# Four transformer layers on 8 cores: mask rows loaded into one partition, fewer and larger early loads, scans that read PSUM, first biases added to x on Pool

**Trace summary.** How to read it: one execution, slowest core, us unless ns; L and a number is a source line. 1 busy time by engine, 2 the same in 40 slices (tenths; PEclk the granted TensorE clock), 3 DMA queues, 4 the chain that set the end, 5 groups by cost and what they waited for, 6 DMA issues and landing times.

```text
span 193.2 us, 4141 instructions; the slowest of 8 cores (188.8 to 193.2 us)
## 1 busy us (share of the span) xinstructions
PE 165.5 (86%) x1604; PEld 132.1 (68%) x1604; DVE 110.4 (57%) x272; ACT 95.0 (49%) x281; POOL 59.4 (31%) x81
## 2 busy tenths in 40 slices
PE   0903999999999998985999999976995699999984
PEld 0801768769797887864889768854783478998652
DVE  6401299861142329396877777888638982115483
ACT  0400269544356254541113665588636875867380
POOL 3004032051511207999930132453136511100000
PEclk9975699999999999999799999999999999999999
DMA  6699389999300000000000000000000000000001
GB/s 173 120 249 331 99 267 281 368 335 409 131 5 3 0 0 0 3 2 0 0 0 3 0 2 3 0 5 0 3 0 0 3 0 3 0 0 3 0 3 56
DMA packets 5205, 13.83 MB, mean 72 GB/s; under 512 B 1761, under 2 KB 3521, under 8 KB 4418
## 3 DMA queue, kind: packets, MB, share of 16 engines
q1 hardware_dynamic: 4306, 12.49, 20.6%
q10 hardware_dynamic: 880, 1.08, 1.8%
HBM read 13.30 MB, written 0.26 MB: 70 GB/s over the span
## 4 chain that ended last, share of the span: by engine, by line
PE 63%; issue 12%; POOL 12%; ACT 7%; DVE 4%; POOLq 0%; DVEq 0%
PE l_banks L590 8%; PE l_banks L606 7%; PE l_banks L399 5%; PE l_banks L506 4%; PE l_banks L766 4%; POOL l_work L1618 3%; PE l_banks L411 3%; ACT l_work L1341 3%; POOL l_work L1616 3%; PE l_banks L427 3%; PE l_banks L526 3%; POOL l_work L1571 2%; PE l_banks L490 2%; POOL l_work L1631 2%; PE l_banks L575 2%
## 5 line engine op out<-in xcount | busy, mean ns | idle before, releaser
L1554 POOL TENSOR_TENSOR l_small<-l_small,scalars 128x1 f32<-128x1 f32 x12 | 6.7, 562 | 36.8 <-DVE l_small L896 36.7
L506 PE MATMUL l_banks<-ident,l_work 128*128 128x128 f32 x80 | 11.7, 279 | 2.7 <-ACT l_work L1341 2.7
L940 DVE TENSOR_REDUCE l_small<-l_work 128x8 f32<-128x512 f32 (+1 forms) x20 | 13.1, 677 | 1.0 <-ACT l_work L1341 1.0
L411 PE MATMUL l_banks<-l_work,w_b 128*128 128x128 f32 x64 | 9.4, 292 | 3.7 <-POOL l_work L1618 3.5
L1372 ACT ACTIVATE l_work<-l_banks,vecs 128x128 f32<-128x128 f32 x32 | 9.7, 367 | 5.7 <-PE l_banks L590 5.6
L506 PEld LDWEIGHTS l_banks<-ident,l_work 128*128 128x128 f32 x80 | 8.9, 141 | 4.8 <-ACT l_work L1341 3.6
L1303 ACT COPY l_work<-l_banks 128x512 f32<-128x512 f32 x18 | 10.5, 608 | 2.7 <-PE l_banks L731 1.8
L1105 DVE TENSOR_TENSOR_SCAN l_work<-l_first,l_work 128x512 f32<-128x512 f32 x8 | 11.6, 1464 | 0.3
L411 PEld LDWEIGHTS l_banks<-l_work,w_b 128*128 128x128 f32 x64 | 8.0, 196 | 4.8 <-POOL l_work L1618 4.5
L399 PE MATMUL l_banks<-l_inT,w_first 128*128 128x256 f32 x16 | 7.3, 636 | 4.7 <-DMA w_first<-in_w_k 4.7
L1618 POOL TENSOR_TENSOR l_work<-l_work,l_xaS 128x256 f32<-128x256 f32 x8 | 7.0, 878 | 12.9 <-DVE l_work L1099 12.6
(11 more groups left out here) (263 smaller groups left out, 424.2 us busy)
## 6 DMA issues: line engine op xcount, KB each, us to landing
w_d<-in_w_d SPq DMA_DIRECT2D x1, 3072.0 KB, 25.7
w_m<-in_w_m SPq DMA_DIRECT2D x2, 1024.0 KB, 11.6
w_c<-in_w_c SPq DMA_DIRECT2D x1, 1792.0 KB, 19.1
w_b<-in_w_b SPq DMA_DIRECT2D x1, 1632.0 KB, 11.4
w_kv<-in_w_kv SPq DMA_DIRECT2D x1, 1024.0 KB, 13.3
consts<-in_consts SPq DMA_DIRECT2D x1, 522.0 KB, 14.0
l_inT<-in_inT SPq DMA_DIRECT2D x2, 256.0 KB, 7.3
w_first<-in_w_k ACTq DMA_DIRECT2D x1, 256.0 KB, 3.8
```

What stands on the lines that cost most here:

```text
L411: ins = pe.matmul(o, w[:, ct, m * P:(m + 1) * P], r, start=(ct == 0), stop=(ct == CT - 1))
L506: ins = pe.transpose(t[:, i * P:(i + 1) * P], L.probs[u][:, i * P:(i + 1) * P], ident[:, :])
L940: v.tensor_reduce(L.den[:, n * u:n * u + n], L.probs[u].rearrange("p (n k) -> p n k", n=n), AX_X, ALU.add).then_inc(L.own_v.sem, L.own_v.up())
```

**Timings so far.**

- time of the profiled execution: 194.99 us
- span of its slowest core (first to last instruction): 193.2 us
- spans of the 8 cores: 188.8 to 193.2 us
- PE busy: 165.5 us (86% of the span)
- DVE, ACT, POOL busy: 110.4, 95.0, 59.4 us
- DMA: 5205 packets, 13.83 MB

**Computes.**

```
l0:  h = [ctx; x] (128 tokens);  q = x Wq + bq;  k, v = h Wkv + bkv        16 heads of 16
     a = softmax(q k / 16, keys of ctx masked) v
     o = a Wo + bo + x;   x = gelu(rmsnorm(o) W1 + b1) W2 + b2 + x
l1:  RWKV-6 block: xa = ln(x); token shift with a low-rank mix; r, k, v, g, decay w
     per head of 8: out = r (u k v' + s);  s = k v' + w s   over 64 steps (a scan)
     x += (groupnorm(out) * silu(g)) Wo;  channel mix: x += sigmoid(.) * (relu(.)^2 Wv)
l2:  self attention (self mask), cross attention on ctx (cross mask), gelu MLP
l3:  cross attention on ln(ctx) (key mask), x += tanh(gate) * (...)
```

**Patch.**

1. `mask0` and `mask3` come as one row into partition 0 of a raw tile that Pool has set to 1 (the value that gives a zero mask) in the other partitions; `share_bf` is 1.0 instead of 1/128, so that the sum over partitions is the one row. Both are issued on ACT's queue, behind a wait on Pool's memsets.
2. Loads merged: x and ctx (`own_in`), ctxT, state, cross mask and columns (`rest_in`), the identity with v0, the gate in `vecs`, `self_mask` in `consts`. o0 moves to SP's queue. SP issues 6 DMAs before m1 where it issued 11.
3. `self_c` is made late, in lane 0's Pool step that waits for `consts` anyway.
4. l0's bias row and value bias are computed once (`pe_bias_rows` group 0, in lane 0 between its q and its masks), ACT copies them, and Pool writes `x_own = x + row` and then `x += row of the MLP`; the matmuls of the biases in both lanes' output rows and MLPs go. Pool clears `bias_rows` first, and the 1-row matmuls become 128-row ones.
5. Scans 0 to 2: DVE multiplies in place in the PSUM bank and scans out of it; the bank is free only after the scan.
6. `ORDER` of all engines and `BUSY` are written anew: 11 fillers at the start, 18 elsewhere, where there were 14 in all.

```
-FIRST = ("k0", "q0", "v0", "o0")
+FIRST = ("k0", "q0", "o0", "v0")
-BIAS = {"self": 1, "cross": 2, "m": 3}
+BIAS = {"l0": 1, "l0m": 2, "self": 3, "cross": 4, "m": 5}
 ORDER = {
     "PE": (
-        "0000001100111111001010001000110111010001000010010110100010111100101011110011001001011101110010101011"
+        "0100100000011111100010010110000110100011001000101110110101010010100101111001100100110011010011010011"
...
     "DVE": (
-        "0001110001000110000111001110111001110000001011111100000110011101100110100011011001010101001010101101"
+        "0001110000101010010010011011100111110000000111111001000110001110110011010011011010010010010110110101"
...
-    "POOL": "001011001000101010000101101111001100110011011000110011",
+    "POOL": "01110010001000011001000100111111001100101011011000110011",
 BUSY = (
     {
-        "l0 probsT 0": 1, "l3 heads": 1, "l3 rows": 4,
+        "start": 11, "l0 v": 1, "l0 normT": 1, "l0 hidden": 1, "cross probsT 1": 1, "cross inv": 1, "l3 heads": 1,
     },
     {
-        "self normT": 2, "cross q": 2, "xT": 3, "l3 probsT 1": 1,
+        "self probsT 0": 2, "self probsT 1": 1, "self inv": 1, "cross scores": 1, "cross probsT 0": 2, "cross rows": 1, "xT": 1, "l3 scores": 1,
+        "l3 probsT 1": 2,
     },
 )
+                self.x_own = flat(self.lora)
@@ PE
             if first:
-                pe.matmul(t[:, C:C + 1], ones_f[0:1, :], eps[0:1, :], start=True, stop=True)
-                pe.wait_ge(sig["x_loaded"].sem, sig["x_loaded"].at())
-            elif tag != "l3":
+                pe.matmul(t[:, C:C + 1], ones_f[:, :], eps, start=True, stop=True)
+            if tag != "l3":
                 pe.wait_ge(sig["bias"].sem, sig["bias"].at(BIAS[tag]))
-            if tag != "l3":
-                pe.matmul(t[:, 0:C], ident[:, :], L.x[:, :], start=True, stop=False)
-            if first:
-                pe.wait_ge(load["rows"].sem, load["rows"].at())
-                pe.wait_ge(load["o0"].sem, load["o0"].at())
-                pe.matmul(t[:, 0:C], ones_f[0:1, :], bias_rows[0:1, 0:C], start=False, stop=False)
-                for k in range(CT):
-                    pe.matmul(t[:, 0:C], vec("bv0", k).to_broadcast([P, P]), w_o[:, k, :], start=False, stop=False)
+                pe.matmul(t[:, 0:C], ident, L.x_own if first else L.x, start=True, stop=False)
...
-            pe.matmul(t[:, 0:C], ident[:, :], L.x[:, :], start=True, stop=False)
-            if tag == "l0":
-                pe.matmul(t[:, 0:C], ones_f[0:1, :], bias_rows[0:1, C:2 * C], start=False, stop=False)
+            pe.wait_ge(L.sig["bias"].sem, L.sig["bias"].at(BIAS["m" if tag == "m" else "l0m"]))
+            pe.matmul(t[:, 0:C], ident, L.x, start=True, stop=False)
...
+            if L.i == 0:
+                pe.wait_ge(load["o0"].sem, load["o0"].at())
+                pe.wait_ge(load["rows"].sem, load["rows"].at())
+                pe_bias_rows(pe, L, 0, ("l0_bo", "l0_b2"), ("bv0", W["l0_o"]), bank=3)
+                yield
             pe.wait_ge(sig["masks"].sem, sig["masks"].at(1))
@@ DVE
-            v.wait_ge(sig["ctx_loaded"].sem, sig["ctx_loaded"].at())
+            v.wait_ge(sig["x_loaded"].sem, sig["x_loaded"].at())
...
-                v.tensor_tensor(L.state[:, i].rearrange("p (e n t) -> p e n t", e=2, t=S), bk.tile(key).rearrange("p (e n t) -> p e n t", e=2, t=S),
-                                L.bk_[:, :, 0:S].unsqueeze(1).to_broadcast([P, 2, MB, S]), ALU.mult).then_inc(bk.taken_sem(key), 1)
+                st = bk.tile(key).rearrange("p (e n t) -> p e n t", e=2, t=S)
+                v.tensor_tensor(st, st, L.bk_[:, :, 0:S].unsqueeze(1).to_broadcast([P, 2, MB, S]), ALU.mult).then_inc(L.own_v.sem, L.own_v.up())
                 if i == 0:
                     v.wait_ge(sig["w_done"].sem, sig["w_done"].at())
-                v.wait_ge(bk.taken_sem(key), bk.taken_at(key))
-                scan(i)
+                v.wait_ge(L.own_v.sem, L.own_v.n)
+                v.tensor_tensor_scan(L.state[:, i], flat(L.wS), bk.tile(key), 0.0, ALU.mult, ALU.add).then_inc(bk.taken_sem(key), 1)
@@ ACT
+            if L.i == 0:
+                s_bias_rows(s, L, 0)
+                yield
...
-            for name in ("k0", "q0", "v0", "o0"):
+            for name in ("k0", "q0"):
                 s.dma_start(wt[name][:, :], a["w_" + name]).then_inc(load[name].sem, 16)
-            s.dma_start(tgate[:, 0:1], a["gate"].partition_broadcast(P)).then_inc(load["gate"].sem, 16)
-            for r in range(2):
-                s.dma_start(self_m[S * r:S * r + S, :], a["self_mask"]).then_inc(load["self_mask"].sem, 16)
+            s.wait_ge(raw_clear.sem, raw_clear.at())
+            for L in lanes:
+                s.dma_start(L.mask0_raw[0:1, :], a["mask0"][L.i]).then_inc(L.sig["mask0_loaded"].sem, 16)
+            s.dma_start(wt["v0"][:, :], a["w_v0"]).then_inc(load["v0"].sem, 16)
+            s.wait_ge(rows_clear.sem, rows_clear.at())
+            s.dma_start(bias_rows[0:1, :], a["rows"]).then_inc(load["rows"].sem, 16)
+            for L in lanes:
+                s.dma_start(L.mask3_raw[0:1, :], a["mask3"][L.i]).then_inc(L.sig["mask3_loaded"].sem, 16)
@@ POOL
+            key = ("bias rows", 0)
+            p.wait_ge(sig["x_loaded"].sem, sig["x_loaded"].at())
+            p.wait_ge(lanes[0].bk.taken_sem(key), lanes[0].bk.taken_at(key))
+            p.tensor_tensor(L.x_own, L.x, bias_row("l0"), ALU.add).then_inc(sig["bias"].sem, 1)
+            p.wait_ge(sig["bias"].sem, sig["bias"].at(BIAS["l0"]))
+            p.tensor_tensor(L.x, L.x, bias_row("l0m"), ALU.add).then_inc(sig["bias"].sem, 1)
+            yield
...
                 p.wait_ge(load["consts"].sem, load["consts"].at())
+                p.tensor_scalar(self_c[:, :], self_m, 10000.0, -10000.0, ALU.mult, ALU.add).then_inc(self_c_ready.sem, 1)
...
+            for L in lanes:
+                p.memset(L.mask0_raw, 1)
+                p.memset(L.mask3_raw, 1)
+            p.drain().then_inc(raw_clear.sem, 1)
+            p.memset(bias_rows[:, :], 0.0).then_inc(rows_clear.sem, 1)
...
-            p.wait_ge(load["self_mask"].sem, load["self_mask"].at())
-            p.tensor_scalar(self_c[:, :], self_m[:, :], 10000.0, -10000.0, ALU.mult, ALU.add).then_inc(self_c_ready.sem, 1)
@@ SP
+            sp.dma_start(flat(lanes[0].inT), a["inT"][0]).then_inc(lanes[0].sig["in_loaded"].sem, 16)
+            sp.dma_start(vecs[:, :], a["vecs"]).then_inc(load["vecs"].sem, 16)
+            sp.dma_start(flat(lanes[1].inT), a["inT"][1]).then_inc(lanes[1].sig["in_loaded"].sem, 16)
+            sp.dma_start(wt["o0"][:, :], a["w_o0"]).then_inc(load["o0"].sem, 16)
             for L in lanes:
...
+                sp.dma_start(L.own_in[:, :], a["own"][L.i]).then_inc(L.sig["x_loaded"].sem, 16)
             for name in ("m1", "m2"):
                 sp.dma_start(wt[name][:, :], a["w_" + name]).then_inc(load[name].sem, 16)
             for L in lanes:
...
+                sp.dma_start(L.rest_in[:, :], a["rest"][L.i]).then_inc(L.sig["rest_loaded"].sem, 16)
```

More of the change, by code:

```diff
@@ L47 @@
 ROWS = ["l0_bo", "l0_b2", "l2_bo", "l2_b2", "l2_bo2"]
-CONSTS = {"same_head": 16, "less_mean": 64, "centre": 128, "spread": 256, "bonus_u": 256, "head_mean": 64, "head_scale": 256, "own_quarter": QUARTERS}
+CONSTS = {"same_head": 16, "less_mean": 64, "centre": 128, "spread": 256, "bonus_u": 256, "head_mean": 64, "head_scale": 256, "own_quarter": QUARTERS, "self_mask": S}
 CONST_AT = {n: sum(list(CONSTS.values())[:i]) for i, n in enumerate(CONSTS)}
@@ L63 @@
 }
-FIRST = ("k0", "q0", "v0", "o0")
-LOADS = {"vecs": 1, "ident": 1, "rows": 1, "consts": 1, "gate": 1, "self_mask": 2,
+FIRST = ("k0", "q0", "o0", "v0")
+LOADS = {"vecs": 1, "rows": 1, "consts": 1,
          "k0": 1, "q0": 1, "v0": 1, "o0": 1, "m1": 1, "m2": 1, "kv": 1, "b": 3, "c": 1, "d": 1}
@@ L266, in bass_four_layers_kernel @@
         ones_f = sb("ones_f", [P])
-        self_m, self_c = sb("self_m", [S]), sb("self_c", [S])
+        self_m, self_c = const("self_mask")[:, 0], sb("self_c", [S])
         class Lane:
@@ L290, in __init__ @@
                 self.sumsq, self.warm = small[:, 18:19], small[:, 19:20]
-                self.cols = small[:, 20:28].rearrange("p (n h b) -> p n h b", n=2, h=CT)
                 self.nmax, self.den = small[:, 28:60], small[:, 60:76]
-                self.ctx_in, self.ctx_xn = (buf(n, 1, C)[:, 0] for n in ("ctx_in", "ctx_xn"))
+                self.ctx_xn = buf("ctx_xn", 1, C)[:, 0]
                 self.xT = part(self.ctx_xn, 0, CT, T)
@@ L313, in __init__ @@
                 self.mask3_raw, self.mask3 = mask3[:, 0:T // 4].bitcast(U8), mask3[:, T // 4:].bitcast(BF16)
-                self.cross_m, self.cross_c = (buf(n, 1, S)[:, 0] for n in ("cross_m", "cross_c"))
+                self.cross_c = buf("cross_c", 1, S)[:, 0]
                 self.state = part(work, 0, 4, 2 * MB * S)
@@ L616, in pe_bias_rows @@
                 at, o = ROWS.index(name) * C, t[:, n * C:(n + 1) * C]
```

(17 more changed lines are left out.)

101 lines of the change are left out of this document (44 added, 57 removed), and 1 row of the table WEIGHTS.

**Predicted.** Up to 80 us PE's fixed sequence behind the start wait bounds, from 80 to 100 PE and Pool by turns; 194.99 - 7.9 - 4.0 - 2.5 + 0.2 + 1.5 = 182.3, less 0.4 gives 181.9, 182 us (177 to 188).

**Effect.** Run time went down by 7.3%.

The changed kernel takes 180.2 us (median of four executions, 179.96 to 180.32), the one before 194.42 beside it: a ratio of 0.927, 95% interval 0.924 to 0.929. Run again later with the last three experiments it took 180.0 us, 0.926 (0.922 to 0.931). 182 was forecast, with a range of 177 to 188. The total is close, yet not for the reasons given: about half of the gain comes from a part of the change to which the prediction gave no step, the new order of the two lanes. Of its own terms, start, biases and clock were off. In some executions of the changed kernel and its variants, among them every execution of four experiments (scans in SBUF, no late fillers, PE work back, q first), at least two cores ran at a granted clock of 0.80 to 0.85 for most of their span; these executions count in no median here, and of them only the spans of the other cores are used.

The account below looks back on a forecast made before the run.

Parts of the forecast that it names:

- Start (-7.9): Kernel start: without Pool's `self_mask` wait, lane 0's v product starts at 19.3 instead of 27.16, -7.9 us (-8.9 to -3.1).
- Biases (-4.0): PE's chain, both lanes: removed bias products of 4.6 us, partly hidden in lane 0's attention, bring -4.0 us (-2.5 to -4.6).
- The step by which each lane loses 0.62 + 1.06 + 0.62: PE's chain: removed row product, L562 and second row product save 2.3 us in each lane, both 4.6.
- the discount for hiding: Lane 0's attention: DVE is nearly as busy as PE, so 4.0 of the 4.6 us was counted.
- Scans (-2.5): Scan stage: scans with PSUM input leave Pool's mix steps unstretched, -2.5 us (-4.2 to +1.5); PE's 3.5 us wait caps it.
- its bound: Scan stage: a PSUM bank stays taken for a scan longer, 1.25 us.
- any such wait as a sign of being wrong: Scan stage: PE waiting for a bank was listed as showing the prediction wrong; no size given.
- scan edit for nothing: Scan stage: banks held 1.25 us longer stop PE as much as Pool's stretched steps did; 185.8 us, chance 0.10.
- Fillers and later clock (+0.2, +1.5): Four more fillers outside the start +0.2 us (0 to +0.9); low clock in 140 to 160 us +1.5 (0 to +2.7).
- The new fillers sit in that stage and should help: Slowest core, 140 to 160 us: fillers should ease a low-clock stretch worth up to 2.7 us; half taken, +1.5.

Follow-up runs that it names:

- PE work back: Changed kernel with 11 more fillers in each lane where the bias products were; no comparable total, 20 spans average 182.0 us against 177.4.
- q first: Changed kernel with q of lane 0 ahead of k of lane 1 on PE; no comparable total, 10 spans average 177.2 us against 177.4.
- three parts in the kernel before: Kernel before with self mask late, scans 0 to 2 from PSUM and the changed kernel's fillers; loads, biases, order old: 192.5 us.

**Why the prediction was right, and where it was wrong.**

**Start (-7.9).** The cause is the one named: the moved self step alone brings 5.0 us. The size was read from one core. On core 6 v came 8.3 us earlier, 27.16 to 18.87, but core 6 had the latest start of the eight; on average v came 5.2 us earlier, and the three cores that started first had tails 1.7 to 2.7 us longer, so the total gains about 5 from the start and not 7.9. The prediction saw part of this and set +1.5 against it, which makes 6.4. Two details differ. Lane 1's input made PE wait 0.8 us, which the prediction did not have, while the bias group, expected at 12 behind a wait of one us, came at 11.9 with none (12.1 with 0.5 on core 2). And the start fillers, which the prediction let end by 6.3, did so at 6.24, all eleven at 0.44 us.

**Biases (-4.0).** Failed in size: 6.6. The step by which each lane loses 0.62 + 1.06 + 0.62 was nearly right (4.4 measured for 4.6), but the discount for hiding was not (the experiment with fillers shows next to none), and what one-partition products cost their neighbours was put at nothing, though the distances give it 1.6. The 6.6 holds in the new order; in the old one the mean tail goes from 167.4 (three parts in the kernel before) to 164.6 (the old order in the changed kernel), 2.8 us.

**Scans (-2.5).** 2.6 when undone in the changed kernel, by the mechanism given: L1616's excess is gone (722 to 728 ns after) and L1618's too, and the new bank wait of 1.1 us is within its bound, though the prediction had named any such wait as a sign of being wrong. One reading was loose: the long Pool steps start while a scan runs but do not end with it, as on core 6 before, where a scan runs from 76.80 to 78.37 and L1616 from 77.26 to 78.90 us. The term is right for this order only; in the old one the bank wait is 2.7 and the edit is worth nothing that shows. The rival "scan edit for nothing" was true of the kernel that the prediction was looking at.

**Fillers and later clock (+0.2, +1.5).** The forecast that a granted clock above 0.95 returns at 140 to 160 us came true, the step behind it did not. "The new fillers sit in that stage and should help": the same fillers leave 0.91 stretches in the old order and only 0.8 us hangs on them in the new one. The new order removes those stretches, so nothing of the 1.5 us is left in the changed kernel. Behind v the profile of core 6 gained 6.8 us where 4.8 were forecast.

**The step that was missing.** The order of the lanes was costed by nothing, except at the start. It is worth 6.8 us in the changed kernel. The medians of the separate steps are 194.4, then 189.4 with the self mask late, 192.5 with scans and fillers too, 186.7 with loads and biases too (and the first steps in the new order), and 180.0 with the order. So the terms -4.0 and -2.5 were too large for the old order, where with all the load and filler changes they bring 2.7 us together, the start was counted too large as well, and the order, left out, made up for both. A part of the total's accuracy is therefore luck. It also works the other way. With old loads and biases the new order takes the mean tail from 167.4 to 165.8, 1.6 us; with the new ones from 164.6 to 159.3, 5.3 us. The new order with PSUM scans and old biases has a tail of 165.8; with 2.6 added for SBUF scans that makes 168.4, an estimate from two runs, above the best 166.0 of the kernel before. Edits and order cannot be priced apart. A likely reason is that the order is fitted to the durations that the edits make; no run shows that by itself.

The rest of the list of what the profile would show: first mask step on Pool at 8.3 (7 to 9 forecast), first k product 2.0, v at 17.1 to 19.2 (18 to 20.5 forecast, so earlier on some cores), scan 1.22 us, no wait for L1618's successor. None of them told of the order.

**What to carry to other kernels.**

Where the order of interleaved work is written out and a change rewrites it, price the order as a part of its own. Two places of the trace before hint at its value, without giving its size: how far the tails of the cores differ behind a common point (2.7 us here, where the order was worth 6.8), and which low-clock stretches they have. An edit that frees one engine by holding a buffer longer may be worth its full price in an order that leaves room for the buffer and nothing in one that doesn't, so try it in both. Read a wait at the start on all cores and not on the slowest alone: core 6 promised 8 us here, and the total got 5. And look at the height of small matmuls between large ones, for a one-row product costs its neighbours too.

**What the runs showed of the hardware.**

- A scan of 512 elements reading its second input from PSUM, written there in place, takes 1221 ns beside busy Pool steps. From SBUF it takes 1654 on average in the same kernel, the two fourth scans, which stay in SBUF, take 1458 beside those 1221, and 1248 is the fastest before. PSUM as a source costs it nothing that these rows show.
- Each of the two records of a float32 matmul of 256 columns takes 426 ns on average on one partition where the 128-partition form takes 379, and the distances of starts around it grow by 0.1 to 0.2 us.
- The first eleven fillers take 0.44 us each, twice their later 0.22, while the clock row of the page reads 9 and the window of the first 6 us reads 1.00. Here the durations showed at which of the two levels (1.2 or 2.4 GHz) TensorE ran at the start, and the granted clock did not.
- The same kernel start ends 7 us apart on eight cores that do the same work (v at 20.1 to 27.2 before), where Pool waits 9.4 to 14.4 us for the small `self_mask` load. With that wait moved and the old loads the cores still differ by 4.7 to 5.5 us (three kernels); with fewer and larger loads by 1.5 to 2.3 (the changed kernel, its repeat, the old order and no start fillers).
